# A new order of all stages, and the flag's branch ahead of the last stages on two engines

### What is the reference?

```python
mod = (_silu(c) @ wmod).reshape(16, 6, 1, -1)
sa, ca, ga, sb, cb, gb = (mod[:, i] for i in range(6))
ga = (2 * (ga >= 0) - 1) * maximum(abs(ga), 0.25)      # gb likewise
h = layernorm(x) * (1 + ca) + sa
x = x + ga * attention(h, w_attn, b_attn, w_proj, b_proj)   # causal softmax, 16 heads
h = layernorm(x) * (1 + cb) + sb
x = x + gb * ffn(h, w_gate, w_up, w_down)
# ffn: h = silu(fp4_linear(x, w_gate)) * fp4_linear(x, w_up); return fp4_linear(h, w_down)
# fp4_linear quantizes both operands in blocks of 16 to the FP4 grid, scale = max(abs) / 6
```

### What does the change do?

All five strings of ORDER are replaced by others. The number of each letter is the same, so the same stages run, except as follows. The last down and the last addition of VectorE and the last store of SyncE are taken out of the common loop and stand behind the reading of the flag and its branch on these two engines; inside the branch they are done first, since the repeat needs them. SyncE's final waits are split accordingly, and the last store has a semaphore of its own. TensorE, ScalarE and GpSimd keep the branch at their end. `res_slot` now counts the uses of a slot of the residual ring pass by pass.

The strings, cut to the end of those of TensorE, ScalarE and VectorE:

```diff
 ORDER = {
     "pe": (
-        "kkTTkkqqVmrVjossqssvqssTTvrvsvssVssvsvrssvvqswssvqsvvrsswvsVsvsswvrvswssvsqsvsvsqsvssvsTwssvwTsw"
...
-        "svvsgrhhsvvsusvvsxdpvssgvsvuhvgsuhrvvssgsvvussvgsvusvvsdxvvhhgugdhuhgpkkkkkugdukxhhgugudkhhgugud"
-        "hhcdhhd"),
+        "TTkkkkqqVVmrjqoqssTTssvssvrsvvssVssvqsvvrssqvssVsvsvrvswsvswwssvsvvrssqvsqTssvsvsTswvsvsswssvvsw"
...
+        "ssdugvvrssusvvshhvvssxpgssvvruguvvssdssvvhhgvvssugssvvudhhvvkxgugudpkkhhgugukdkhhdxguguhhgugukck"
+        "hhddhhd"),
     "act": (
...
-        "sXhsasgrssygslsahhssgssxghhrsyssXasssgshlgshyrssasgxsgssssaXyhhgghaghlgxXhhgaghaghghhahh"),
...
+        "sssrXhaygssgslsahhssgxssgrysssshhasXsgssrlygssxshsahsgsgssyhhXaggahhglghhxaXgghahgghhahh"),
     "dve": (
...
-        "sQhgrptogunyusdlhohgxyduXrghnyuhsQopdytguhlrgusxhoXgungusydQhhouyduhnsptohlxuXDudQsuousdeouusdfo"
-        "HddR"),
...
+        "usQhrpogtugusldhxhoynXygdrgnuushhoQptguylxgrudshnhoggXyuudshhQyounusdpthohuluxdsXDdoQuuseouusoHd"
+        "fddR"),
```

The branch:

```diff
+        LAST = {"dve": [(B - 1, "down", (NT - 1,)), (B - 1, "res_out", (NT - 1,))],
+                "sp": [(B - 1, "store", (NPAIR - 1,))]}
...
         def every_stage(stages, engine, first=0):
 
             for _, b, name, unit in plan[engine]:
-                if name in stages and not (first and name in SETUP):
+                if name in stages and not (first and name in SETUP) and (b, name, unit) not in LAST.get(engine, ()):
                     stages[name](b + first, *unit)
+
+        def last_stages(stages, engine):
+
+            for b, name, unit in LAST[engine]:
+                stages[name](b, *unit)
...
             every_stage(stages, "sp")
             sp.wait_ge(flag_stored, 16)
-            again = sp.value_load(flag_dram, min_val=0, max_val=1)
-            all_stored(1)
-            with sp.If(again):
+            with sp.If(sp.value_load(flag_dram, min_val=0, max_val=1)):
+                last_stages(stages, "sp")
+                all_stored(B - 1, NPAIR - 1)
                 every_stage(dict(stages, row_max=take_max), "sp", B)
-                all_stored(2)
+                all_stored(2 * B - 1, NPAIR - 2)
+            sp.wait_ge(last_out, 1)
+            settle(sp)
+            sp.dma_start(out[B - 1, (NT - 2) * P:NT * P, :].rearrange("(t p) c -> p t c", p=P),
+                         res_pair(B - 1, NPAIR - 1)).then_inc(last_stored, 16)
+            all_stored(B - 1, NPAIR - 2)
+            sp.wait_ge(last_stored, 16)
...
             dve.wait_ge(flag_stored, 16)
             with dve.If(dve.value_load(flag_dram, min_val=0, max_val=1)):
+                last_stages(stages, "dve")
                 every_stage(dict(stages, row_max=take_max), "dve", B)
+                down_ready(2 * B - 1, NT - 1)
+            down_ready(B - 1, NT - 1)
+            gated_down(B - 1, NT - 1).then_inc(last_down, 1)
+            tile = res_pair(B - 1, NPAIR - 1)[:, 1, :]
+            dve.wait_ge(last_down, 1)
+            nc.vector.tensor_tensor(tile, tile, dn_gated[:, :], ALU.add).then_inc(last_out, 1)
```

More of the change, by code:

```diff
@@ L59 @@
     "pe": (
-        "kkTTkkqqVmrVjossqssvqssTTvrvsvssVssvsvrssvvqswssvqsvvrsswvsVsvsswvrvswssvsqsvsvsqsvssvsTwssvwTsw"
-        "vrwvssVVsvsqsvvssqwssvvswwwssvssvrspvvspssvsqsvssvsqsvssTxsvsvgurgvvssuTsgussgvvssVsvsvssuhssvxs"
-        "hvrvsgvssqVssduhhvvsrqsdvvgsspssvuvsgrsvvsqsspussvvgrhusvvsqsshxsvvsguvrssvgdssvvusvvhhsgrssvvds"
-        "svvuvssvgrssvvusvvxhshvsspvrvssguguvsdvvshvvhssgrussvvdgvssvhuvssvhxvvssgpvvrssuguvvssdhhvvssgud"
-        "svvsgrhhsvvsusvvsxdpvssgvsvuhvgsuhrvvssgsvvussvgsvusvvsdxvvhhgugdhuhgpkkkkkugdukxhhgugudkhhgugud"
@@ L65 @@
-        "hhcdhhd"),
+        "TTkkkkqqVVmrjqoqssTTssvssvrsvvssVssvqsvvrssqvssVsvsvrvswsvswwssvsvvrssqvsqTssvsvsTswvsvsswssvvsw"
+        "rssvVVvsswqssvvqssvswwsvwssvwwssvrpvvsspqssvsqssvsvssvTssxvssvgugTrssvvugssugsvvssVssvvssuxssvsv"
+        "Vvvrhhqssdsshhgssvvugvvrsspssdssvvqruvvssgqsspssvvuqgvrssuxsvhhssgsvvugrssvvdvvssusvvshhgrssvvds"
+        "svvuvssvgrssvvuxsvvshvssvrhgssvvpussvvgussvvdhhrssvvgdvvssughssvvuhssvvrxpssvvgugussvvdhhsvvsgvv"
+        "ssdugvvrssusvvshhvvssxpgssvvruguvvssdssvvhhgvvssugssvvudhhvvkxgugudpkkhhgugukdkhhdxguguhhgugukck"
@@ L66 @@
+        "hhddhhd"),
     "act": (
-        "nTTqqnrVVvssvvsqsvqsTsTrsbssysssbrVssyssqsbqswrsssywVbssnsvrssbswysqswssbsqsssTswwsTsvwvvwbrssVs"
-        "yVsqsbssqswsswsswsvsnwrsysslssssxqsssqssXlTssrvggyssTsgxsasgssVssssshsXsrhsasgsqvyVshvhssrqsyssg"
-        "sssrlssagssyqvsgsxrhsysqsshXsgslrassygssvshshrgssxyassvssrgsyssXshshasrvsgygsssalhhsgsrssygxsshs"
-        "sXhsasgrssygslsahhssgssxghhrsyssXasssgshlgshyrssasgxsgssssaXyhhgghaghlgxXhhgaghaghghhahh"),
+        "nTTqqnVVvrvvvqqssssTssTbrssysssbqVsrssybssqVsvvvsvbrsssyswwwsbsnrsssyqqsbssssTssssTsswwwrbssVVss"
@@ L71 @@
+        "ywbvssqqsssswwwsswwssnyrsslsssqxsssssqssXlTgssrgTssyxssagsgssssVsssssrXaVyhhqsssshhgssrvyssssgls"
+        "sqrxyssssgvvaqvssrqgssXshsyhlssaggrsysxvvsssshhvagrsysssssgrsysXssssrahhgyssssglsshharssgyssgxhs"
+        "sssrXhaygssgslsahhssgxssgrysssshhasXsgssrlygssxshsahsgsgssyhhXaggahhglghhxaXgghahgghhahh"),
     "dve": (
-        "amiTTqaqrMOqqcTTrWcWrcaqWrqwcwyWcyrWqwcwWcyqwTwTnwrwWcayqWwqrwnwpwtplxXqFtQqlyrgugxuyTsXTgougusr"
-        "hQhogyqndhuhyrnqdptgusrlgoyqpuxgryXuhtqhQsrgulogxdunhhysyrXdgruogunQshphroguytgyusdohlgrhuxdgXhu"
@@ L74 @@
-        "sQhgrptogunyusdlhohgxyduXrghnyuhsQopdytguhlrgusxhoXgungusydQhhouyduhnsptohlxuXDudQsuousdeouusdfo"
-        "HddR"),
+        "amiTTqqaMqOqracrTTWcWcrqWcqrWcwrywwWcqqWrcaTyyyTwwwWcnWqwnqwwwwwrptlxFXpqtqQlgruxgyuysTTXgoguusQ"
+        "ohhqryndhghryunptdglxrqXusgqpyurogqutQshhlrgyxogudnushhXgyyrdrougnuQsrhyohgptguusdhhlrogdyyxguXh"
+        "usQhrpogtugusldhxhoynXygdrgnuushhoQptguylxgrudshnhoggXyuudshhQyounusdpthohuluxdsXDdoQuuseouusoHd"
+        "fddR"),
     "pool": (
-        "nansstssssssssssssssssssnsssssssssssssssssssssssnssssssspessesssldsxsssssslssssdsssesssxoshsssss"
@@ L78 @@
-        "ssosshssrsssrssslssessosshssdxssssslsssohssrssdsssrsoxsssshpesssswsohlsrsssssoshsrdssxesssolshss"
-        "ssorhrsssssdsxsessohlssrsssoshsdxsssroherolhrohrohrr"),
+        "nantssssssssnssssssssssssssssssssssspsssssssssssssssssnsssseessldssxslsssssssessdssohssssxssssss"
+        "ssohsssrssssssslrssdessssxosshslsssssssohssssdrsssrxosssssshspssssoehlsswssssrohrdxsssssseosshsl"
+        "ordsssssrshsxseohlssssssssssdrohsssxroherolhrrohohrr"),
     "sp": (
-        "ooLssssrsrsosSysdrysrsrsywesaesysseosrysrnelslsysserslsyersyeessrrtslyrysyrsaenseyrrseeytlysryer"
@@ L82 @@
-        "ytelreyedtrleyyeretyletftt"),
+        "ooLssswsorsrsssSyrsysarrnssyssorysseeeeyllssrslsyssrydeeseyressryrtlssseryrsyeaysssnrrytleeryyrt"
+        "ryleeyeerteldyyreeytelfttt"),
 }
@@ L661, in adaln_block @@
             sem(k) for k in ("sums_checked", "fine_counted", "flagged", "flag_stored", "settled"))
+        last_down, last_out, last_stored = (sem(k) for k in ("last_down", "last_out", "last_stored"))
         def at_least(eng, s, value):
@@ L690, in adaln_block @@
                  "late_loads", "load_down", "store_rows", "w_scale", "w_abs", "w_round", "w_T", "w_fix", "check", "flag")
+        LAST = {"dve": [(B - 1, "down", (NT - 1,)), (B - 1, "res_out", (NT - 1,))],
+                "sp": [(B - 1, "store", (NPAIR - 1,))]}
+        for engine, few in LAST.items():
+            assert [tuple(stage[1:]) for stage in plan[engine]][-len(few):] == few
         def every_stage(stages, engine, first=0):
             for _, b, name, unit in plan[engine]:
-                if name in stages and not (first and name in SETUP):
+                if name in stages and not (first and name in SETUP) and (b, name, unit) not in LAST.get(engine, ()):
                     stages[name](b + first, *unit)
+        def last_stages(stages, engine):
+            for b, name, unit in LAST[engine]:
+                stages[name](b, *unit)
         BANK_OF = {use: i % NBANKS for i, use in enumerate(USES)}
@@ L887, in res_slot @@
         def res_slot(n, p):
-            i = n * NPAIR + p
-            return i % RES_RING, i // RES_RING
+            ahead, i = divmod(n * NPAIR + p, B * NPAIR)
+            slot = i % RES_RING
+            return slot, ahead * len(range(slot, B * NPAIR, RES_RING)) + i // RES_RING
         def res_pair(n, p):
@@ L1047, in _, with all_stored @@
                       "y_recip": y_recip_moves, "store": store, "flag": flag_out}
-            def all_stored(passes):
+            def all_stored(n, p):
+                slots = [res_slot(n_, p_)[0] for n_ in range(n + 1) for p_ in range(NPAIR) if (n_, p_) <= (n, p)]
                 for slot in range(RES_RING):
-                    sp.wait_ge(stored[slot], len(range(slot, passes * B * NPAIR, RES_RING)) * 16)
+                    sp.wait_ge(stored[slot], slots.count(slot) * 16)
             every_stage(stages, "sp")
             sp.wait_ge(flag_stored, 16)
-            again = sp.value_load(flag_dram, min_val=0, max_val=1)
-            all_stored(1)
```

(17 more changed lines are left out.)

### What does the profiler show before the change?

One profiled execution on the slowest core, in us unless ns is written; L12 is line 12 of the kernel. 1 busy time (PEld: TensorE's weight loads), 2 busy tenths in 40 slices (PEclk: granted clock), 3 DMA queues, 4 the chain that ended last, 5 costly groups with the idle time before them and its releaser, 6 DMA issues. The chain is left out here.

```text
span 381.1 us, 8024 instructions; the slowest of 8 cores (375.5 to 381.1 us)
## 1 busy us (share of the span) xinstructions
PE 352.9 (93%) x2713; PEld 241.0 (63%) x2713; DVE 265.6 (70%) x530; ACT 253.4 (66%) x387; POOL 207.9 (55%) x325
## 2 busy tenths in 40 slices
PE   7988889899999999999999999999999998898983
PEld 7977444445534474576666666776777666797752
DVE  5442469677965776554888857797798698588860
ACT  1235878999999998875778778578557675234220
POOL 8301754504144618673887677976656648561730
PEclk9996989999999999999999999999999999999997
DMA  6946344564463050235223512002003000100001
GB/s 159 288 128 129 83 125 105 117 178 89 114 165 93 8 113 2 51 66 133 65 56 87 128 44 70 10 2 65 0 9 79 1 9 27 40 3 28 2 28 37
DMA packets 27574, 27.97 MB, mean 73 GB/s; under 512 B 8678, under 2 KB 19588, under 8 KB 27524
## 3 DMA queue, kind: packets, MB, share of 16 engines
q1 hardware_dynamic: 27524, 27.36, 29.0%
HBM read 10.30 MB, written 2.11 MB: 33 GB/s over the span
## 5 line engine op out<-in xcount | busy, mean ns | idle before, releaser
L1290 ACT ACTIVATE prob<-psS 128x1024 f32<-128x1024 f32 (+2 forms) x160 | 146.4, 942 | 42.5 <-PE psY L1840 23.4
L1107 POOL TENSOR_SCALAR_AFFINE_SELECT prob<-prob 128x128 f32<-128x128 f32 (+1 forms) x176 | 64.9, 396 | 67.3 <-ACT prob L1290 66.8
L1840 PE MATMUL psY<-prob,v_ones 128*17 128x256 f32 (+1 forms) x960 | 80.0, 426 | 5.2 <-POOL prob L1107 4.8
L1777 PE MATMUL psW<-wgu,xqT 128*128 128x352 f32 x384 | 73.6, 334 | 5.0 <-DVE arena L1593 1.4
L1777 PEld LDWEIGHTS psW<-wgu,xqT 128*128 128x128 f32 x384 | 60.6, 188 | 15.8 <-issue 7.5
L1820 PE MATMUL psS<-qst,kst 64*128 64x256 f32 (+1 forms) x480 | 67.5, 362 | 1.7 <-ACT prob L1290 0.7
L1820 PEld LDWEIGHTS psS<-qst,kst 64*128 64x128 f32 x480 | 37.4, 187 | 46.1 <-issue 28.5
L1840 PEld LDWEIGHTS psY<-prob,v_ones 128*17 128x17 f32 x960 | 18.5, 95 | 35.1 <-POOL prob L1107 14.3
L858 DVE SCALAR_TENSOR_TENSOR arena<-arena,by_blocks 128x704 f32<-128x704 f32 (+1 forms) x30 | 29.4, 980 | 1.0
L868 DVE SCALAR_TENSOR_TENSOR arena<-step,arena 128x704 f32<-128x704 bf16 (+1 forms) x22 | 22.0, 1002 | 9.8 <-ACT step L863 9.6
L1777 PE MATMUL psW<-hT,wqkv 128*128 128x512 f32 x96 | 27.3, 422 | 1.5 <-DVE hT L1498 1.5
(11 more groups left out here) (152 smaller groups left out, 525.7 us busy)
## 6 DMA issues: line engine op xcount, KB each, us to landing
kst<-parts_k SPq DMA_DIRECT2D x48, 128.0 KB, 2.4
qst<-parts_q SPq DMA_DIRECT2D x48, 128.0 KB, 2.5
x_norm<-x SPq DMA_DIRECT2D x4, 512.0 KB, 5.6
x_res<-x SPq DMA_DIRECT2D x8, 256.0 KB, 3.2
out<-x_res SPq DMA_DIRECT2D x8, 256.0 KB, 2.2
y_all<-y_raw SPq DMA_DIRECT2D x48, 32.0 KB, 2.0
prob<-w_mod SPq DMA_DIRECT2D x1, 1024.0 KB, 13.7
rows<-mod_dram SPq DMA_DIRECT2D x4, 256.0 KB, 3.6
```

Of the source, the lines that this page charges most:

```text
L1107: ins = nc.gpsimd.affine_select(out=tile, in_=tile, compare_op=ALU.is_ge, fill=0.0, base=0, pattern=[[0, places], [1, P]], channel_multipl ...
L1290: nc.scalar.activation(weights(n, sg, g, kb, r), score_banks(n, sg, g, kb, r), ACT.Exp, scale=D ** -0.5).then_inc(exped, 1)
L1777: last = nc.tensor.matmul(out_ap, *((a, w) if weight_moves else (w, a)), start=(i == 0), stop=(i == len(todo) - 1))
L1840: last = nc.tensor.matmul(psY[j * M:j * M + D + 1, off:off + w], v_ones[:, kb, g * GH + j, :], weights(n, sg, g, kb, r)[:, t, i * w:(i + 1 ...
```

### How long did it take before?

| what | value |
|---|---|
| time, median of 3 runs | 384.21 us (382.62 to 385.92) |
| the profiled execution's own time | 382.81 us |
| its span on the slowest core | 381.1 us (cores: 375.5 to 381.1) |
| TensorE busy | 352.9 us, 93% |
| VectorE, ScalarE, GpSimd busy | 265.6, 253.4, 207.9 us |
| mean granted TensorE clock, by core | 0.972 to 0.986 |

### Did it help?

Change in run time: -2.7%.

The changed kernel took 373.14 us (median of 4 runs, 371.68 to 374.88) against 383.41 us for the kernel before (median of 4 runs in the same comparison). The ratio is 0.9726, with a 95% interval from 0.9679 to 0.9773: 10.3 us less. The profiled execution spans 365.6 to 373.1 us by core, and its mean over the cores is 368.7 us against 378.2 us.

What follows compares the result with a forecast made beforehand. The prediction took TensorE, busy 352.9 of 381.1 us, to bound most of the span; 0.8 us (last tile) plus 1.5 us (branch), new order about zero, gave 2.3 us off 384.2: 381.8 us, between 376.5 and 387.5.

Steps and rivals of the forecast that it cites:

- That a new order of the same stages can't shorten TensorE's work in the stretch from 80 to 320 us: From 80 to 320 us TensorE is busy 38.4 to 39.8 of every 40 us; reordering can't shorten that work.
- the term "about zero" for the new order: Body of the kernel: the new order could win 1 or 2 us in the first 80 us, or lose the same in waits.
- The prediction's strongest way to slower: TensorE takes on new waits for GpSimd's masks or ScalarE's exponentials, each up to 1 us; eight more give 389 us.
- The branch: At the end: flag reading and branch leave SyncE's and VectorE's path, TensorE keeps its own; 1.5 us gained, not 3.
- The last tile's chain: At the end: the tile before is transposed earlier, so ScalarE's two evacuations come earlier; gives some 0.8 us.
- The clock, and the first 80 us: First 80 us, TensorE idle 9.5 us, clock granted at 0.91 and 0.96: an order could win 1 or 2 us.

### Why was the prediction wrong?

The prediction was 381.8 us, with a range from 376.5 to 387.5 us; the kernel took 373.14 us, against 383.41 us before, which is below the range. It is faster, as forecast, but by 10.3 us and not by about 2.

**That a new order of the same stages can't shorten TensorE's work in the stretch from 80 to 320 us: this step failed, and with it the term "about zero" for the new order.** It took a nearly gapless TensorE for one that works at a fixed cost. In fact the cost of its work depends on what follows what. Scores matmuls use 64 rows of the array, values matmuls 17 columns, nearly all the rest the whole of it, and each change between the three goes with about 0.18 us more. TensorE's busy time fell from 350.0 to 343.6 us in the mean of the cores, for the same 2713 matmuls, while its idle time stayed (20.0 and 19.2 us). The test was made the other way round: with 22 pairs of neighbours swapped in the new order, so that changes rose from 244 to 288, the start to start times of the matmuls without waits rose from 323.9 to 331.0 us, idle time fell (19.2 to 16.4 us), and the kernel took 377.66 us instead of 373.14. The Trainium skill, "TensorEngine Tiling (Array Packing)", section "Key Properties", says that changing the tiling mode drains TensorE; the trace agrees in kind, with 0.4 us for the two changes that one such swap added (3.01 against 3.40 us for the same matmuls).

**The main cause is the order, and in it the fewer changes of kind.** With the order alone the kernel took 374.36 us against 383.66 us, ratio 0.9752. The new order has 244 changes where the old one had 277; the sum of start to start times without waits fell from 330.0 to 323.9 us in the mean of the cores, which is 0.18 us for each of the 33. With the 2.4 us at the ends and 1.1 us of waits and low clock together that makes, but for rounding, the 9.5 us by which the mean span fell. The order's part in the time is shown by a run; that about 6 us of it are the changes of kind rests on this accounting, on single stages in the traces, and on the run with 44 changes more, which by its time alone gives 0.10 to 0.14 us for a change (0.17 us when the idle time that fell is added to its 4.5 us). No run got the gain by fewer changes alone.

**Fewer changes on TensorE alone didn't help.** The kernel before with fewer changes on TensorE alone had a lower cost without waits too (324.0, 326.9 and 327.8 us for 250, 259 and 264 changes), and was slower every time (393.6, 388.85 and 389.65 us), since waits and low clock rose from 39.6 to 56.0, 48.7 and 49.9 us. The prediction's strongest way to slower, new waits for ScalarE's exponentials and GpSimd's masks, is in part what happened there, and in part in the changed kernel too: the waits for the exponentials, 0.7 us before on core 4, were 9.7, 3.2 and 6.9 us in these three and 3.7 us in the changed kernel. In the changed kernel the waits for the masks fell (4.8 to 3.9 us) and others did, so that the idle time in all didn't grow. It is likely, and not shown, that this is so because all five engines were reordered together: the 22 swaps on TensorE alone that added changes to the changed kernel brought no new idle time. The 389 us which the prediction gave for this way took eight waits at a little under 1 us each on top of its 382.

**The branch: right in mechanism, too small in size.** The prediction gave 1.5 us to taking the flag's reading off the path of SyncE and VectorE, since TensorE keeps its own behind the last matmul. With the branch alone the kernel took 380.38 us, ratio 0.9925, or 2.9 us (1.5 to 4.3 us by the interval). From the last addition to the end it is 3.1 us in the mean of the cores instead of 5.6, though TensorE kept its branch at its end, so that one stands hardly in the way of the end any more (it was not moved by itself).

**The last tile's chain: the gain of 0.8 us did not come.** ScalarE no longer held up the step, as forecast (it starts on the last tile at 355.23 us on core 7, where VectorE's scaling ends at 355.20 us). But TensorE now had two down products in front of the last transposes and reached them 1.3 us after VectorE was done, where it had been 0.1 us; and VectorE's first scaling took 0.77 us instead of 0.19. From the last gate and up matmul to the last transposes it is 9.0 us after, 8.0 us before. Something else made up for it, not foreseen and so luck for the forecast: the last down product took 3.02 us on all cores, while it had taken 4.71 us on four of the eight in the kernel before, where the granted clock was at its lower level for part of it; that is 0.8 us in the mean of the cores.

**The clock, and the first 80 us: no gain there.** The prediction had looked for the order's gain, if any, in this part. When the first 69 stages are done, at about 70 us, the new order is 1.3 us behind.

What stays open: how waits and low clock share their 1.1 us, since the granted clock alone differs from core to core (0.962 to 0.991 in the changed kernel). It is also open what the changes to and from values bring, 14 of the 33, which no run varied by themselves, and why fewer changes on TensorE alone bring waits that outweigh them.

### What carries over to other kernels?

A TensorE that is 93% busy, and up to 99% in its fullest stretch, can still be made faster by order: count how often it changes between matmuls of different row or column use, and time such a change from start to start in the trace, as no idle time shows it. Group stages of one kind, but look at the other engines' orders too, and at the waits afterwards: shifting TensorE by one place in 13 to 24 spots against fixed partners cost 6 to 10 us in the kernel before. A flag that is read at the end is cheap to take off the path: put the reading where the engine waits anyway.

### What did the runs show of the hardware?

A change between 64-row, 17-column and full matmuls goes with about 0.18 us more (the slope over eight kernels with 244 to 288 changes), none of it shown as idle time.

The same VectorE scaling of 44 columns took 0.19 us in the kernel before, where GpSimd's multiplications had ended at 363.66 us, ahead of its start at 363.83, and 0.77 us in the changed kernel, where GpSimd was in two of them until 353.76 us and the scaling ended at 353.81. VectorE was held until GpSimd was done. Over all cores of the two traces 219 of these scalings took about 0.19 us, and 69 took 0.27 to 1.13 us; each of the 69 ended 0.04 or 0.05 us after the end of a GpSimd instruction that overlapped it.

TensorE's clock at the end was lower on some cores of the old order. Core 5, the last matmuls of the kernel before, then rows of its busy times with the granted clock as the third figure from the end (0.50 is 1.2 GHz, 1.00 is 2.4 GHz), then the last matmuls of the changed kernel:

```profile
363.19 0.87 PE L1890 MATMUL psW<-ident,arena 128*128 128x128 f32 x6 [0.65 <-DVE arena L834]
364.74 4.71 PE L1900 MATMUL psW<-x_norm,hq_odd 128*128 128x256 f32 x12 [0.68 <-ACT hq_odd L1339]
```

```profile
364.90:368.20 3.30, 3.30 (x9) 2.60 (x9) 0.00 (x0) 0.00 (x0) 0.00 (x0) 0.50 0.05 12
368.40:369.50 1.10, 1.05 (x4) 0.32 (x3) 0.01 (x1) 0.00 (x0) 0.00 (x0) 1.00 0.00 0
```

```profile
357.71 0.88 PE L1923 MATMUL psW<-ident,arena 128*128 128x128 f32 x6
...
359.26 3.02 PE L1933 MATMUL psW<-x_norm,hq_odd 128*128 128x256 f32 x12 [0.68 <-ACT hq_odd L1359]
```

The same 12 matmuls took 4.71 us where the granted clock was 0.5 from 364.88 to 368.29 us, and 3.02 us where it was 1.0. In the old order TensorE had idled twice, 0.65 and 0.68 us, right ahead of and behind the last transposes; in the new one it had two down products one right behind the other, and then one gap of 0.68 us. Four of eight cores of the kernel before, and five of eight with the new branch and the old order, had the slower product; with the new order none of 16 had, with either branch. The gaps don't decide it alone: core 7 of the kernel before had both and kept the higher level.
